# Small float32 matmuls with a 32-column table stationary and four token blocks on four column groups

## The diff under test

Every small float32 product now has a table of 32 columns as the stationary side (mostly zeros, or a sliding window into a table of one-hot columns) and the 128 tokens of a block as the moving side; the four blocks go to the four groups of 32 columns of TensorE, and their results to partitions 0-31, 32-63, 64-95, 96-127 of one 128 x 128 tile. The results have heads (or experts) on partitions and tokens along the free axis. Sums that used to lie side by side are now added up on VectorE, tile after tile. Router logits and the sums of the keys, which are used with tokens on partitions, are turned back by one 128 x 128 matmul each, after a copy on ScalarE or VectorE. The head scales are already rows, so their turn through TensorE and the copy on ScalarE go away, and the store to HBM becomes four smaller ones. The combination rows take one matmul instead of four. VectorE's steps on head scales are 128 x 128 elements instead of 128 x 32.

```diff
-wr = sb("wr", [P, KD, E]); sel8 = sb("sel8", [P, P // DK]); pair_sel = sb("pair_sel", [P, 2])
+wr = sb("wr", [P, KD, ROWS])                       # ROWS = 32
+pair_rows, sum_rows = sb("pair_rows", [P, PAIR_W]), sb("sum_rows", [P, ROWS + 1])
...
+def row_block(k):
+    return slice(ROWS * k, ROWS * k + ROWS)
 def head_sums(b, t):
     pe.wait_ge(agg_sq_done, upto(b, NP_, t + 1))
     for k in range(NB):
-        ins = mm(side[:, 2 * k:2 * k + 2], sq_a[:, k * P:(k + 1) * P], pair_sel[:, :],
+        ins = mm(side[row_block(k), 0:P], pair_rows[:, PAIR_AT - 2 * t:PAIR_W - 2 * t], sq_a[:, k * P:(k + 1) * P],
                  start=True, stop=True)
     ins.then_inc(n_full, 1)
 def qk_sums(b, n):
...
-        ins = mm(side2[:, at:at + 8], squares(b, n)[0][:, k * P:(k + 1) * P], sel8[:, :], start=True,
+        ins = mm(side2[row_block(k), tile_cols(n)], sum_rows[:, 1 - n % 2:1 - n % 2 + ROWS],
+                 sq[:, k * P:(k + 1) * P], start=True, stop=True)
-def router(b, ks=range(NB)):
+def router(b):
     pe.wait_ge(xf_done, upto(b, 2, 2))
+    pe.wait_ge(set_done, 3)
+    for m in range(KD):
+        for k in range(NB):
+            ins = mm(side[row_block(k), 0:P], wr[:, m, :], xf[:, m, k * P:(k + 1) * P],
...
+def turn_router(b):                                # between two values() of round 7
+    pe.wait_ge(r_done, upto(b, 1, 1))              # ScalarE's copy of the logits
+    turn(side[:, P:2 * P], rows_sb[:, :], id32[:, :]).then_inc(rt_full, 1)
+def turn_keys(b):                                  # round 12
+    pe.wait_ge(qn_read, upto(b, QN_STEPS, NQ))
+    turn(side2[:, 0:P], rows_sb[:, :], id32[:, :]).then_inc(kt_full, 1)
 def combine_rows(b, bank):
-    for k in range(NB):
-        ins = mm(bank[0:E, k * P:(k + 1) * P], sc_m[:, k, :], id32[:, :], start=True, stop=True)
-    ins.then_inc(ct_full, 1)
-def head_rows_of(b, half):
-    pe.wait_ge(an_step, upto(b, 2 * HEAD_STEPS, HEAD_STEPS * (half + 1)))
-    for k in range(NB):
-        ins = mm(side[0:HH, k * P:(k + 1) * P], an_a[:, k, HH * half:HH * half + HH], id32[:, :],
-                 start=True, stop=True)
-    ins.then_inc(wt_full, 1)
+    mm(bank[:, 0:P], mix[:, :, :].rearrange("p k e -> p (k e)"), id32[:, :], start=True,
+       stop=True).then_inc(ct_full, 1)
...
 def head_norms(b, t):                              # VectorE
     dve.wait_ge(n_full, upto(b, NP_, t + 1))
-    v.tensor_copy(an_a[:, :, 2 * t:2 * t + 2],
-                  side[:, 0:2 * NB].rearrange("p (k h) -> p k h", h=2)).then_inc(n_done, 1)
+    norms = an_a[:, t // NB, :]
+    if t % NB:
+        dve.wait_ge(n_done, upto(b, NP_, t))
+        tt(norms, norms, side[:, 0:P], ALU.add).then_inc(n_done, 1)
+    else:
+        dve.wait_ge(heads_kept, upto(b, 2 * 16 * NB, 0))
+        v.tensor_copy(norms, side[:, 0:P]).then_inc(n_done, 1)
 def head_scales(b, half):                          # VectorE
-    a, y, t, inv = an_a[:, :, hs], an_y[:, :, hs], an_t[:, :, hs], qn_a[:, parity(b), :, hs]
+    a, y, t, inv = an_a[:, half, :], an_y[:, :], an_t[:, :], qn_a[:, parity(b), :]
...
-def heads_copy(b, half, last):                     # ScalarE
-    a(rows_sb[0:HH, :], side[0:HH, :], ACT.Copy).then_inc(wt_done, 1)
+def router_rows(b):                                # ScalarE
+    act.wait_ge(r_full, upto(b, 1, 1))
+    act.wait_ge(combine_kept, upto(b, 16 * NB, 0))
+    a(rows_sb[:, :], side[:, 0:P], ACT.Copy).then_inc(r_done, 1)
...
 def keep_heads(b, half):                           # SyncE
-    sp.wait_ge(wt_done, upto(b, 2, half + 1))
-    sp.dma_start(head_rows[parity(b)][HH * half:HH * half + HH, :], rows_sb[0:HH, :]).then_inc(
-        heads_kept, 16)
+    sp.wait_ge(an_step, upto(b, 2 * HEAD_STEPS, HEAD_STEPS * (half + 1)))
+    for k in range(NB):
+        at = ROWS * k + HH * half
+        sp.dma_start(head_rows[parity(b)][HH * half:HH * half + HH, k * P:(k + 1) * P],
+                     an_a[at:at + HH, half, :]).then_inc(heads_kept, 16)
```

More of the change, by code:

```diff
@@ L44 @@
 NQ = QK_W // P
+ROWS = P // NB
+PAIR_AT = 2 * NP_ - 2
+PAIR_W = PAIR_AT + ROWS
 V_AT = QK_W
@@ L112 @@
 QN_AT = tuple(i + 1 for i in QK_AT)
+KT_AT = 12
 V0_AT = (11, 12, 13, 14)
@@ L343, in up_bank, with tile_cols @@
             return av if b == 0 and e == 0 else wk
+        def tile_cols(n):
+            at = (n + 1) % NQ * P
+            return slice(at, at + P)
+        def row_block(k):
+            return slice(ROWS * k, ROWS * k + ROWS)
         def half_cols(n):
@@ L578, in qk_lengths, with key_lengths, key_scales, query_scales @@
             def qk_lengths(b, n):
+                kind, second = n // 2, n % 2
+                sums = (qn_a[:, parity(b), :], rows_sb[:, :])[kind]
                 dve.wait_ge(qn_full, upto(b, NQ, n + 1))
-                kind, half = n // 2, n % 2
-                v.tensor_scalar(qn_a[:, parity(b), :, H * kind + half:H * (kind + 1):2],
-                                side2[:, NB * 8 * n:NB * 8 * (n + 1)].rearrange("p (k h) -> p k h", k=NB),
-                                eps_qk[:, 0:1], None, ALU.max).then_inc(qn_read, 1)
-            def qk_scales(b):
-                a = qn_a[:, parity(b), :, :]
-                dve.wait_ge(qn_read, upto(b, NQ, NQ))
+                if second:
+                    dve.wait_ge(qn_read, upto(b, QN_STEPS, n))
+                    tt(sums, sums, side2[:, tile_cols(n)], ALU.add).then_inc(qn_read, 1)
+                else:
+                    if kind:
+                        dve.wait_ge(score_done, upto(b, 1, 1))
+                    v.tensor_copy(sums, side2[:, tile_cols(n)]).then_inc(qn_read, 1)
+            def key_lengths(b):
+                dve.wait_ge(kt_full, upto(b, 1, 1))
+                v.tensor_scalar(kn_a[:, :, :], side2[:, 0:P].rearrange("p (k h) -> p k h", h=ROWS)[:, :, 0:H],
+                                eps_qk[:, 0:1], None, ALU.max).then_inc(qn_read, 1)
+            def key_scales(b):
+                a = kn_a[:, :, :]
+                dve.wait_ge(qn_read, upto(b, QN_STEPS, QN_STEPS))
+                v.reciprocal(a, a).then_inc(kn_step, 1)
+            def query_scales(b):
+                a = qn_a[:, parity(b), :]
+                dve.wait_ge(qn_read, upto(b, QN_STEPS, 2))
+                v.tensor_scalar(a, a, eps_qk[:, 0:1], None, ALU.max).then_inc(qn_step, 1)
+                dve.wait_ge(qn_step, upto(b, 2, 1))
                 v.reciprocal(a, a).then_inc(qn_step, 1)
@@ L608, in value_scales @@
                 yield from rsqrt(link, a, y, t)
-                yield from link(tt(y, y, qn_a[:, parity(b), :, H + HH * half:H + HH * half + HH], ALU.mult))
+                yield from link(tt(y, y, kn_a[:, :, hs], ALU.mult))
                 link.end((half + 1) * VN_STEPS)
@@ L676, in route @@
                 yield from link(v.reciprocal(cnt[:, :], cnt[:, :]))
-                yield from link(v.scalar_tensor_tensor(out=sc_m[:, :, :], in0=sc_s[:, :, :], scalar=ROUTE_SCALE,
+                dve.wait_ge(set_done, 2)
+                yield from link(v.scalar_tensor_tensor(out=mix[:, :, 0:E], in0=sc_s[:, :, :], scalar=ROUTE_SCALE,
                                             in1=cnt[:, :].unsqueeze(2).to_broadcast([P, NB, E]),
@@ L962, in _ @@
             low_chunk(1)
+            key_lengths(0)
+            key_scales(0)
             value_sums(0, 3)
@@ L1001, in body @@
                         and_light(qk_lengths(nb, QN_AT.index(i)))
+                    if not last and i == KT_AT:
+                        and_light(key_lengths(nb))
                     if i in [sums_at(t) for t in range(NP_ - 1)]:
@@ L1036, in body @@
                     if not last and i == QN_AT[-1]:
-                        qk_scales(nb)
+                        query_scales(nb)
+                    if not last and i == KT_AT:
+                        key_scales(nb)
                 weigh(b, EA - 1)
@@ L1087, in tokens_hi @@
                 a(xh[:, parity(b), :, :], xf[:, :, :], ACT.Copy).then_inc(xh_done, 1)
+            def router_rows(b):
+                act.wait_ge(r_full, upto(b, 1, 1))
+                act.wait_ge(combine_kept, upto(b, 16 * NB, 0))
+                a(rows_sb[:, :], side[:, 0:P], ACT.Copy).then_inc(r_done, 1)
             def router_scores(b):
-                act.wait_ge(r_full, upto(b, 1, 1))
+                act.wait_ge(rt_full, upto(b, 1, 1))
                 act.wait_ge(route_step, upto(b, ROUTE_STEPS, 0))
-                a(sc_s[:, :, :], side[:, 0:NB * E].rearrange("p (k e) -> p k e", e=E),
+                a(sc_s[:, :, :], side[:, P:2 * P].rearrange("p (k e) -> p k e", e=ROWS)[:, :, 0:E],
                   ACT.Sigmoid).then_inc(score_done, 1)
@@ L1134, in combine_copy @@
                 act.wait_ge(ct_full, upto(b, 1, 1))
-                act.wait_ge(heads_kept, upto(later(b, -1), 32, 0))
-                a(rows_sb[:, :], bank[0:E, :], ACT.Copy).then_inc(ct_done, 1)
+                act.wait_ge(kt_full, upto(b, 1, 1))
+                a(rows_sb[:, :], bank[:, 0:P], ACT.Copy).then_inc(ct_done, 1)
             def heads_tanh(b, half):
```

(65 more changed lines are left out.)

64 lines of the change are left out of this document (27 added, 37 removed).

## The computation

```python
xn = layernorm(x)
# attention, 16 heads, key width 16, value width 64
q, k, v = l2norm(q), l2norm(k), l2norm(v)
attn = square(relu(q @ k.T))
aggr = attn @ v
out = tanh(norm(aggr)) * aggr / norm(aggr) * tanh(silu(gates))     # norms per token and head
attention = out @ Wout
# 16 routed experts (4 used per token, chosen by group), 2 shared ones
scores = sigmoid(xn @ router.T)
combine = weights of the top 4 experts of the top 2 groups, scaled by 2.5
ffn = sum_e combine[:, e] * down_e(silu(gate_e(xn)) * up_e(xn)) + shared
y = x + attention + ffn
```

## Baseline

| | us |
|---|---|
| median of 3 runs | 387.09 (385.99 to 387.39) |
| profiled execution | 386.39, slowest core's span 384.6 |
| TensorE busy | 345.2 (90%) |
| VectorE busy | 283.3 (74%) |
| ScalarE busy | 229.8 (60%) |
| GpSimd busy | 92.2 (24%) |
| small float32 matmuls that the change touches, busy | 15.6 head sums, 7.7 query and key sums, 3.9 router, 4.2 head rows, 2.2 combination rows |

### Its profile

One profiled execution on the slowest core, in us unless ns is written; L12 is line 12 of the kernel. 1 busy time (PEld: TensorE's weight loads), 2 busy tenths in 40 slices (PEclk: granted clock), 3 DMA queues, 4 the chain that ended last, 5 costly groups with the idle time before them and its releaser, 6 DMA issues.

```text
span 384.6 us, 5946 instructions; the slowest of 8 cores (381.5 to 384.6 us)
## 1 busy us (share of the span) xinstructions
PE 345.2 (90%) x2000; PEld 181.7 (47%) x2000; DVE 283.3 (74%) x575; ACT 229.8 (60%) x353; POOL 92.2 (24%) x77
## 2 busy tenths in 40 slices
PE   0999866879999799999999889999999999999994
PEld 0556332334455354434454764445444444455473
DVE  2766999989989898997668954546656866556863
ACT  2777847486687666676649416566364364464941
POOL 0032053111215111113110651121137211212172
PEclk9999989899999999999999989999999999999999
DMA  7948987310120423000017421000131110012031
GB/s 186 314 151 205 307 297 218 143 27 30 53 72 13 138 82 94 28 29 22 22 64 247 138 82 56 20 35 30 43 78 44 56 28 30 27 43 70 9 104 55
DMA packets 18109, 35.47 MB, mean 92 GB/s; under 512 B 2400, under 2 KB 9696, under 8 KB 16672
## 3 DMA queue, kind: packets, MB, share of 16 engines
q1 hardware_dynamic: 18080, 35.11, 29.0%
HBM read 29.72 MB, written 5.37 MB: 91 GB/s over the span
## 4 chain that ended last, share of the span: by engine, by line
issue 65%; POOL 20%; PE 5%; DVE 5%; DMA 2%; ACT 1%; POOLq 1%; SPq 0%; DVEq 0%; ACTq 0%
POOL hl L1397 10%; POOL v_sb L1390 5%; POOL qk_st L1407 3%; DMA id<-ident 2%; POOL sq_u L1407 1%; PE sim_pair L1435 1%; POOL sq_a L1407 1%; PE wk L1435 1%; ACT wa_h L1193 1%; PE acc L1435 1%; PE acc L1622 1%; DVE vn_a L596 1%; PE sim_pair L1498 1%; DVE wa_l L821 1%; DVE slots L809 0%
## 5 line engine op out<-in xcount | busy, mean ns | idle before, releaser
L686 DVE TENSOR_TENSOR ring<-ring 128x1024 f32<-128x1024 f32 x64 | 81.3, 1271 | 48.0 <-ACT ring L1224 47.6
L1397 POOL TENSOR_TENSOR hl<-hf,hh 128x512 f16<-128x512 f32 x36 | 43.4, 1205 | 234.2 <-ACT hh L1240 234.2
L1224 ACT ACTIVATE ring<-sim_pair 128x1024 f32<-128x1024 f32 x64 | 65.1, 1017 | 13.7 <-PE sim_pair L1522 9.3
L1435 PE MATMUL wk<-xh,slots 128*128 128x512 f16 x260 | 67.9, 384 | 2.0 <-ACT sg L1231 0.9
L1541 PE MATMUL av<-ring,v_sb 128*64 128x512 f32 x256 | 64.2, 619 | 5.5 <-DVE ring L686 5.3
L1240 ACT ACTIVATE hh<-hf 128x512 f16<-128x512 f32 x36 | 22.6, 627 | 56.8 <-DVE hf L705 56.8
L1565 PE MATMUL acc<-slots,hh 128*128 128x256 f16 x144 | 39.2, 273 | 7.8 <-POOL hl L1397 4.0
L1567 PE MATMUL acc<-slots,hl 128*128 128x256 f16 x144 | 39.4, 273 | 0.0
L1566 PE MATMUL acc<-slots,hh 128*128 128x256 f16 x144 | 39.4, 273 | 0.0
L1435 PEld LDWEIGHTS wk<-xh,slots 128*128 128x128 f16 x260 | 23.0, 98 | 34.4 <-issue 9.8
L1435 PE MATMUL wk<-xl,slots 128*128 128x512 f16 x130 | 39.1, 383 | 0.0
(11 more groups left out here) (275 smaller groups left out, 618.9 us busy)
## 6 DMA issues: line engine op xcount, KB each, us to landing
comb<-comb_rows SPq DMA_DIRECT2D x32, 256.0 KB, 3.2
slots<-w_exp SPq DMA_DIRECT2D x6, 1152.0 KB, 15.6
comb<-head_rows SPq DMA_DIRECT2D x32, 128.0 KB, 3.0
qk_rows<-qk_st SPq DMA_DIRECT2D x12, 256.0 KB, 2.7
raw_wa<-wa SPq DMA_DIRECT2D x2, 1024.0 KB, 10.1
qt<-qk_rows SPq DMA_DIRECT2D x2, 1024.0 KB, 7.6
kt<-qk_rows SPq DMA_DIRECT2D x2, 1024.0 KB, 8.0
x_sb<-x SPq DMA_DIRECT2D x2, 512.0 KB, 10.4
```

The source lines that it names most:

```text
L686: tt(tiles, tiles, tiles, ALU.mult).then_inc(square_done, 2)
L1224: a(ring[:, 2 * s % NR_:2 * s % NR_ + 2, :], sim_pair[s % 2][:, :, :], ACT.Relu).then_inc(relu_done, 2)
L1397: tt(hl[:, n % 2, :], hf[:, n % 2, :], hh[:, n % 2, :], ALU.subtract).then_inc(h_lo, 1)
L1435: ins = mm(dst, w[k], xx[k], start=first and i == 0, stop=last and i == n - 1)
```

## Expected

TensorE was taken to bound the rounds: 18 to 19 us less work there, less about 4 us in the preparation, VectorE's wider steps and possible waits, left a 10 to 11 us gain: 376.5 us, range 370 to 385 us.

## Timing with the edit

New time over old: 0.9957, so close to no change.

The kernel after takes 385.81 us (median of 14 runs, the lowest 385.1), beside 387.48 us for the kernel before on the same chips: a ratio of 0.9957, with a 95% interval of 0.9945 to 0.9969. It is faster by 1.7 us, where 10 to 11 us were forecast, and its time lies just above the range given. Some executions of either kernel ran 12 to 18 us longer; the medians include them, the ratios do not.

A forecast was written before the change was run, and what follows sets the result against it.

The forecast's parts named there:

- 4 us of it lost in the preparation: Preparation: about 4 us of TensorE's saved work lies where TensorE has gaps, so it does not reach the end.
- What the small matmuls give back: TensorE: column groups work at the same time, a head-sum call falls from 0.98 to about 0.45 us; 18 to 19 us saved.
- That TensorE sets the pace in the rounds: Rounds of both elements: TensorE busy 36.0 of 36.0 and 49.6 of 50.0 us, so time freed there should shorten the kernel.
- Cost one, the wider steps on VectorE: VectorE head steps: some 100 ns more on each of 17 steps, four times, about 7 us, binding partly in the first element.
- Cost two, the new wait for the router logits: Turns back on TensorE: the two turns may wait for their copies; no size given for the wait.
- The tail: Kernel end: the hop through TensorE and ScalarE goes, against about 1.7 us of wider steps and four stores; at most 1 us.
- The prediction's way to a slower kernel, 391 us: Column groups do not overlap, a call stays at 1.0 us, VectorE's 7 us and waits bind; slower by over 0.5%: 0.08.

## Looking back

### Why the prediction was wrong

The direction was right, the size wrong by a factor of six: 1.7 us were won where 10 to 11 were forecast. The forecast took 18 to 19 us off TensorE, called 4 us of it lost in the preparation, and took off some 4 us more for wider steps on VectorE and new waits. Two of these steps failed. The 14 to 15 us of TensorE time outside the preparation were counted at their full length, and they are not worth it: with both costs of the change taken away, the kernel gained only 7.8 us. And the costs came to 6.5 us, since a new wait in the preparation was put at nothing.

**What the small matmuls give back: right as busy time of their groups, less in TensorE's queue.** The prediction had a call of head sums (the sums of squares of a head pair) fall from 0.98 to 0.45 us and TensorE lose 18 to 19 us of work. Its 16 calls went from 15.6 to 6.8 us, 0.43 us each, and all small matmuls from 33.6 to 13.7 us. The four blocks do work at the same time on four column groups: four passes of a call start within 20 ns and the next four 0.11 us after the first, where before the change each pass started 0.11 us behind the last. When every head sum was done twice, the 128 further passes added 3.5 us, 27 ns each, where in the kernel before 64 passes fewer took 7.2 us away, 112 ns each. The Trainium skill, page "TensorE: Matmul & The Clock Gate", section "Packing small matmuls", says that matmuls placed on different column groups run concurrently; by that rule, the trace agrees. But busy times of groups overlap. From the start of the matmul ahead of a call to the start of the one behind it, 1.10 us passed before and 0.67 us after the change in the second element: a call frees 0.43 us of the queue and not 0.55, as its first pass now comes 0.31 instead of 0.22 us behind the matmul ahead. TensorE's whole busy time fell by 10.7 us.

**That TensorE sets the pace in the rounds: right for the second element, wrong for much of the first.** This is the step that cost the forecast most, some 7 us (14 to 15 less 7.8). In the second element's rounds TensorE's busy time fell by 3.6 us and they took 3.1 us less. In the first element's it fell by 7.7 us and they took about 2 us less, about 3 us with both costs taken away. With half of the head sums left out of the kernel before, 7.2 us of TensorE work, and nothing else touched, it took 382.1 us instead of 387.3: the second element's rounds gave 2.8 us for 3.2 us of work, the first element's about 1.5 us for as much. The prediction read the first element from 84 to 120 us, where TensorE is full, and the first 84 us were taken as preparation. The rounds begin at 50 us, and from 50 to 104 us TensorE was idle for 8.8 of 54 us and VectorE for 2.1; this stage took 54 us in every kernel measured, so the 1.2 us of TensorE's busy time saved in it were lost. That VectorE paces it is read from these busy times; no run shortened VectorE's work there. The element's later rounds gave 2.0 us for the other 6.5 us, and VectorE's idle time in them fell from 16.4 to 12.3 us; what else held them back is open.

**Cost one, the wider steps on VectorE: 4.0 us, about what was taken off, in other places than said.** The prediction had the size of a step right (0.1 us more, measured 288 against 188 ns) and let 7 us of them "bind partly in the first element". With the head norms and scales computed on 32 of 128 columns (three of the four token blocks left out), the kernel after fell from 385.8 to 381.9 us: 1.7 us between the elements, 1.2 us in the tail, 0.9 us in the first element, 0.3 us in the second. At the end of each element the chain of 17 scale steps and then the multiplications of all heads stand one behind another on VectorE, and there TensorE waits for them.

**Cost two, the new wait for the router logits: 2.3 us, named but not priced.** In the preparation the turn of the logits stands in TensorE's queue 2.5 us ahead of ScalarE's copy that it needs, since ScalarE first splits a weight section (2.0 us) and stores the next product. TensorE stood idle for 2.5 us, the granted clock then fell to 0.64 from 28 to 32 us, a mix of 1.2 and 2.4 GHz, and pairs of passes took 1.03 instead of 0.59 us. With that turn, and ScalarE's sigmoid that reads it, moved behind the next product and sums, and the same work, the clock stayed at full speed and the kernel took 383.5 us. How much of the 2.3 us is the wait and how much the clock was not separated. The prediction said that the turns "may wait for their copies"; it gave up the 4 us of preparation as no gain, but not as a loss. It became a loss of 1.8 us.

**Both together.** With both costs taken away the kernel takes 379.4 us, 7.8 us less than before the change: the change by itself wins 7.8 us, and its two costs take 6.5 us of that back.

**The tail: nothing won where at most 1 us was forecast, and for another reason.** The prediction set the saved hop through TensorE and ScalarE against wider steps and four stores, and left the wait for the late rows standing. The hop did go, and the 3.8 us that VectorE waited for the late rows with it. Yet the tail went from 27.8 to 27.9 us. The multiplications of the heads begin 1.0 us later, behind the wider steps. The rest went to GpSimd: before the change its subtractions fell into the time in which VectorE waited, and now they run beside VectorE's multiplications. Seven of these take 1.5 to 1.65 us instead of 0.68 and 0.75, an excess of 6.0 us on one core, against 2.8 us before. The wait became contention, 3.2 us of it. With GpSimd's steps cut to an eighth of their width, no multiplication of the tail took over 0.85 us, the tail became 5.0 us shorter, all of it in the multiplications (17.2 to 12.2 us), and the kernel took 374.5 us. The Trainium skill, page "SBUF — State Buffer", section "Who interferes with whom", states that the port pair which VectorE and GpSimd share is an exclusive lock, and that a VectorE instruction with two SBUF inputs contends with a GpSimd instruction that reads SBUF. These multiplications have two such inputs, and by that rule the trace agrees: 1.65 against 0.68 us.

**What stays open.** TensorE's wait of 1.6 us for the turned key sums before the first round, with a clock of 0.58 between 48 and 52 us, was not tried by itself. Why the first element's rounds after 104 us gave back less than a third of TensorE's time saved there was not followed round by round. The outcome stayed on the faster side. The prediction's way to a slower kernel, 391 us, did not occur: its first condition, column groups that do not overlap, was false.

### What to carry to other kernels

Price a saving by the stage it lies in: leave half of the work out of the unchanged kernel and cut the trace into stages; here a microsecond freed on TensorE was worth 0.9 us in one and under half in another. Look at every stage, the first rounds too, before one engine is called the limit. When a change swaps a layout, look for the element-wise chain that reads it, above all where it stands alone at the end of a stage: here 96 more columns on 17 dependent steps, four times, cost 4.0 of the 7.8 us that the change is worth. A matmul that waits for another engine's copy belongs as late in TensorE's queue as its reader allows; here moving one was worth 2.3 us.

### What the runs showed of the hardware

- A pass of 128 float32 columns on a 32-column group costs 27 ns when others fill the other groups (3.5 us for 128 passes), although a single one lasts 273 ns; the first eight of a call cost 0.43 us. In the layout before a pass cost 112 ns (7.2 us for 64).
- A TensorE idle of 2.5 us in the preparation was followed by a granted clock of 0.64 over 4 us; with a longest idle of 0.9 us in the same place the clock stayed at 1.00.
- VectorE's multiplications of two SBUF tiles (128x512, float32) last 0.68 and 0.75 us alone and 1.5 to 1.65 us beside GpSimd's subtractions. With GpSimd's 16 subtractions of the attention result shortened, 11.3 us of the kernel after go away, 6.1 us between the elements and 4.9 us in the tail; 9.7 us of it lie between the first and the last multiplication of each element (19.0 to 14.3 and 17.2 to 12.2 us).
- Rounds are nearly deterministic: most stages of the rounds agree to 0.1 us among the eight cores, so one profile shows differences of 0.3 us stage by stage that the spread of the total time hides.
